# A layout change: five attention weights stored by partition in DRAM

**Profiler page.** One profiled execution on the slowest core, in us unless ns is written; L12 is line 12 of the kernel. 1 busy time (PEld: TensorE's weight loads), 2 busy tenths in 40 slices (PEclk: granted clock), 3 DMA queues, 4 the chain that ended last, 5 costly groups with the idle time before them and its releaser, 6 DMA issues.

```text
span 2616.0 us, 41242 instructions; the slowest of 8 cores (2611.7 to 2616.0 us)
## 1 busy us (share of the span) xinstructions
PE 2552.3 (98%) x12486; PEld 1170.8 (45%) x12486; DVE 1662.1 (64%) x2284; ACT 1259.1 (48%) x1811; POOL 81.6 (3%) x123
## 2 busy tenths in 40 slices
PE   5999999999999999999999999999999999999998
PEld 2444444444444444444444444444444444444443
DVE  2555456777777775657657657657667667657544
ACT  2355554544445443553553653653653653653542
POOL 1000000000000000000000000000000000000000
PEclk8999999999999999999999999999999999999999
DMA  9555544554555413224324324324423423423322
GB/s 181 132 188 178 172 150 127 160 145 141 144 157 163 135 45 102 93 92 141 115 98 136 121 94 139 124 93 133 129 93 126 137 90 120 146 86 121 117 86 93
DMA packets 108420, 329.96 MB, mean 126 GB/s; under 512 B 8626, under 2 KB 25266, under 8 KB 100018
## 3 DMA queue, kind: packets, MB, share of 16 engines
q1 hardware_dynamic: 80706, 235.06, 28.3%
q0 software_dynamic: 27504, 92.28, 12.8%
HBM read 272.78 MB, written 65.01 MB: 129 GB/s over the span
## 4 chain that ended last, share of the span: by engine, by line
PE 90%; issue 3%; DVE 2%; ACT 2%; DMA 1%; DVEq 0%; POOL 0%; ACTq 0%; POOLq 0%
PE pb L594 25%; PE pv L563 12%; PE pb L521 8%; PE pb L458 8%; PE pb L493 8%; PE psm L563 8%; PE stsq L563 8%; PE pb L469 8%; DMA prep<-wk_n 1%; PE pv L508 1%; PE pv L480 1%; PE pb L424 1%; DVE acc L1219 1%; ACT t L845 0%; DVE xop L1037 0%
## 5 line engine op out<-in xcount | busy, mean ns | idle before, releaser
L594 PE MATMUL pb<-hop,wur 128*128 128x512 bf16 x3584 | 790.4, 379 | 16.3 <-DVE acc L1219 16.3
L594 PEld LDWEIGHTS pb<-hop,wur 128*128 128x128 fp8e4 x3584 | 349.9, 98 | 444.0 <-issue 29.6
L563 PE MATMUL pv<-xop,wur 128*128 128x512 f16 x1536 | 386.2, 379 | 1.1 <-DVE t L1158 0.2
L563 PE MATMUL psm<-xop,wur 128*128 128x512 f16 x1024 | 262.6, 379 | 1.3 <-ACT t L873 1.1
L563 PE MATMUL stsq<-xop,wur 128*128 128x512 f16 x1024 | 262.8, 379 | 0.0
L493 PE MATMUL pb<-xns,wgs 128*128 128x512 bf16 x1024 | 240.9, 381 | 0.0
L563 PEld LDWEIGHTS pv<-xop,wur 128*128 128x128 fp8e4 x1536 | 146.2, 97 | 189.1 <-issue 21.1
L458 PE MATMUL pb<-xns,wa 128*128 128x512 bf16 x1024 | 225.3, 381 | 1.8 <-ACT wa L733 0.9
L521 PE MATMUL pb<-qs,wos 128*128 128x512 bf16 x1024 | 226.4, 379 | 0.2 <-DVE qs L1115 0.2
L469 PE MATMUL pb<-wvs,xns 128*128 128x512 bf16 x1024 | 223.6, 379 | 0.0
L1181 DVE TENSOR_TENSOR hop<-hop,h 128x512 bf16<-128x512 bf16 x128 | 54.4, 425 | 220.4 <-ACT h L816 220.4
(11 more groups left out here) (126 smaller groups left out, 2905.8 us busy)
## 6 DMA issues: line engine op xcount, KB each, us to landing
wur<-wq SPq DMA_DIRECT2D x256, 448.0 KB, 3.6
stg<-wu_t SPq DMA_DIRECT2D x64, 1024.0 KB, 5.5
xf<-x_t SPq DMA_DIRECT2D x64, 512.0 KB, 4.4
out_t<-acc POOLq DMA_DIRECT2D x31, 1024.0 KB, 6.7
xmid<-xmo SPq DMA_DIRECT2D x16, 1024.0 KB, 10.0
xr<-xmid POOLq DMA_DIRECT2D x32, 512.0 KB, 6.2
wq<-wt POOLq DMA_DIRECT2D x32, 448.0 KB, 5.6
xb<-xmid POOLq DMA_DIRECT2D x7, 2048.0 KB, 21.1
```

What stands on the lines that cost most here:

```text
L563: mm = e.matmul(bank[:], w[:, OP[P], kc, :], xop[:, OP[P], kc, :], start=(P in (1, 2, 5) and kc == 0), stop=(kc == 3), skip_group_check=True)
L594: mm = e.matmul(bank[:], wur[unit_2(q, k // 4) % RING][:, OP[P], k % 4, :], hop[:, k, OP[P], :], start=(P in (1, 2, 5) and k == 0), stop=( ...
```

**Starting point.**

- median of three runs: 2617.82 us (2616.95 to 2618.06)
- the profiled execution's own time: 2617.63 us
- its span, slowest core: 2616.0 us
- spans of the eight cores: 2611.7 to 2616.0 us
- granted TensorE clock, mean by core: 0.994 to 0.997
- TensorE (matmul) busy: 2552.3 us, 98%
- VectorE busy: 1662.1 us, 64%
- ScalarE busy: 1259.1 us, 48%
- software DMA queue: 27504 packets, 92.28 MB, 12.8% of 16 engines
- hardware DMA queue: 80706 packets, 235.06 MB, 28.3% of 16 engines

**Reference program.**

```python
# attention, on x = layernorm(x)
Q = x @ W_q.T;  K = x @ W_k.T;  V = x @ W_v.T
decay = sigmoid(log_decay[0])
mask = where(diff >= 0, decay ** diff, 0)              # inside chunks of 32 positions
S = einsum('bncd,bnkd->bnck', Qc, Kc) * mask
O = einsum('bnck,bnkd->bncd', S, Vc).reshape(B, T, D)
gate = sigmoid(x @ W_g.T)
out = gate * O @ W_o.T + x
# feed-forward, on x = layernorm(x)
h = gelu(einsum('bsd,fd->bsf', x, ternary(W1)) + b1)
out = einsum('bsf,df->bsd', h, ternary(W2)) + b2
# the layer
x = x + attention(layernorm(x));  x = x + feed_forward(layernorm(x))
```

**Patch.** The host stores each of the five weights as 128 rows of 8 x 1024 values: row p holds, one after the other, the rows p, 128 + p, ..., 896 + p of the matrix. The SBUF tiles, the order of the transfers and all that computes stay as they are. A partition's part of one transfer of W_q or W_k was two runs of 4 KB and is now one of 8 KB; that of W_v, W_g and W_o was eight runs of 4 KB and is now one of 32 KB.

```diff
-    wq_n = nc.dram_tensor("wq_n", [D, D], F32, kind="ExternalInput")
+    wq_n = nc.dram_tensor("wq_n", [128, DC * D], F32, kind="ExternalInput")
...
             for c in range(4):
-                src = [[D, 128], [128 * D, 2], [1, D]]
-                e.dma_start(wqn[:, 2 * c:2 * c + 2, :], bass.AP(wq_n, 2 * c * 128 * D, src)).then_inc(s_wqk[c], 16)
-                e.dma_start(wkn[:, 2 * c:2 * c + 2, :], bass.AP(wk_n, 2 * c * 128 * D, src)).then_inc(s_wqk[c], 16)
+                src = [[DC * D, 128], [D, 2], [1, D]]
+                e.dma_start(wqn[:, 2 * c:2 * c + 2, :], bass.AP(wq_n, 2 * c * D, src)).then_inc(s_wqk[c], 16)
+                e.dma_start(wkn[:, 2 * c:2 * c + 2, :], bass.AP(wk_n, 2 * c * D, src)).then_inc(s_wqk[c], 16)
             for nm, dst, src in (("wv", wvs, wv_t), ("wg", wgs, wg_t), ("wo", wos, wo_t)):
-                e.dma_start(dst[:], bass.AP(src, 0, [[D, 128], [128 * D, DC], [1, D]])).then_inc(s_w[nm], 16)
+                e.dma_start(dst[:], bass.AP(src, 0, [[DC * D, 128], [D, DC], [1, D]])).then_inc(s_w[nm], 16)
...
+def _by_partition(w):
+    return np.ascontiguousarray(w.reshape(DC, 128, D).transpose(1, 0, 2).reshape(128, DC * D))
...
-        "wq_n": np.ascontiguousarray(np.asarray(L0_attn_W_q, np.float32)),
+        "wq_n": _by_partition(np.asarray(L0_attn_W_q, np.float32)),
...
-        "wv_t": np.ascontiguousarray(np.asarray(L0_attn_W_v, np.float32).T),
+        "wv_t": _by_partition(np.asarray(L0_attn_W_v, np.float32).T),
```

**Forecast.** TensorE was taken to bound the kernel, with the loads on the path only at the start. 0 us for run cost, 1 us off for the last pair and nothing for W_v gave 2617.8 - 1 = 2616.8 us, range 2610 to 2623.

**Outcome.** Slower: a run takes 1.3% more time than it did.

The kernel became slower: the ratio of after to before is 1.0126, 95% interval 1.007 to 1.0183. Before took 2617.04 us in this comparison. In five of the eight recorded executions of after the cores of one die (in the profiled one not that of core 5) ran at a lower granted clock, so the plain median of 2731.18 us says little: the three undisturbed ones took 2640.84, 2642.88 and 2642.95 us, 24 to 26 us or 1.0% more than before, and one of 2674.46 us lifts the ratio above that.

A forecast was written before the change was run, and what follows sets the result against it.

The forecast's parts named there:

- TensorE sets the time, and what the start loses is carried to the end: Whole kernel: TensorE is busy for 98% of the span, so a gain or loss at the start carries over one for one.
- Longer runs save nothing in transfer: Weight loads: 4 KB runs already go at the rate of 8 KB runs, about 21 GB/s an engine; 0 us booked.
- The queues take turns by packet: Loads at the start: if so, x's share falls from a third to a fifth, first weight pairs some 2 us sooner each.
- x's 2 MB were to go ahead of most of the last pair of W_q and W_k: Start of the kernel: that pair therefore gains less than the first pairs, and TensorE gives some back; 1 us off booked.
- Crowding by 32 KB runs: Loads of x: pieces come 10 us later, TensorE stops about 6 us, 2624 us; slower by over 0.2% got chance 0.13.
- VectorE's sums and the statistics: Behind x's loads: if x came 10 us later, these would stop TensorE for about 6 us.

**Why the prediction was wrong.**

The prediction was 2616.8 us, 1 us less than before, with 2623 us at the worst; the measured loss was 24 to 26 us. The main cause: the first sub-block of x, 2 MB in packets of 2 KB on another queue, was held up by the long runs of the weights, so that its last piece landed at 64.1 us instead of 37.3, and TensorE stood still for 20.8 us behind it. (These and all times within the kernel are those of core 5.) With the change W_q and W_k come in runs of 8 KB and W_v, W_g and W_o in runs of 32 KB, all in place of 4 KB. That the run length does it is shown by the kernel that kept the new addresses but cut the runs back to 4 KB: 2620.1 us, x there at 38.0 us. That the 32 KB runs do most of it, once 8 KB runs have made x late enough to meet them, is shown by three others. With the 8 KB runs for W_q and W_k alone the kernel took 2625.2 us, with the 32 KB runs for W_v, W_g and W_o alone 2617.0, and with both, but W_v, W_g and W_o issued only after x had landed, 2619.3, against 2641 to 2643 for the whole change.

Point by point:

- **TensorE sets the time, and what the start loses is carried to the end.** Right. The projection by wa (W_q^T W_k, the product that TensorE forms at the start) began at 88.66 us instead of 65.76, 22.9 us later, and that core's span grew by 21.0 us. It adds up: the 40 matmuls that follow the product's first six tiles began 21.6 us later and took 10.08 us instead of 8.80.
- **Longer runs save nothing in transfer, since 4 KB runs already go at 21 GB/s an engine.** Nearly right. The software queue took 69.4% of 16 engines for 90 us, 999 us, where it had taken 71.3%, 1027 us, 2.7% less for the same bytes. W_v landed 8.5 us sooner, at 55.7 us instead of 64.2, having been issued 1.5 us sooner, and nothing waited for it.
- **The queues take turns by packet.** This mechanism was right. From 50 to 60 us after, 107 packets of the weights and 107 of x's queue went; from 19 to 23.3 us before it was 252 and 255. The times fit too, as an estimate. At the 21 GB/s on each of 16 engines, 336 GB/s, a piece of x of 0.52 MB with an equal number of packets of weight needs 1.57 MB or 4.7 us beside 4 KB runs, 2.62 MB or 7.8 us beside 8 KB and 8.9 MB or 27 us beside 32 KB. Measured from piece to piece: 4.3 and 4.7 us before; 7.0 and 10.3 us after; and 22.6 us for the last piece after, which met some 8 KB runs first. The last piece before doesn't fit: it took 9.3 us, twice the sum, with 736 packets of weights and only 165 of x's queue from 28 to 37.3 us, so turns of one packet each don't account for it. What does stays open. The Trainium skill, DMA: Bandwidth & Descriptors, section Queues, rings and completion order, says that each DMA engine goes round-robin between the queue rows that have work and switches only between packets. The trace agrees, by the 107 packets beside 107, with the whole 32 KB run as one packet.
- **The step that failed: x's 2 MB were to go ahead of most of the last pair of W_q and W_k, which gave 1 us off.** Before, x was complete 7.0 us ahead of that pair; after, it came 21.4 us behind it. The turns were worked out for the weights' gain and not for x's loss. By the same sum x's pieces come 8 us apart beside 8 KB runs, so the fourth is still under way when W_q and W_k are through (42.7 us), and the first 32 KB runs then cost it up to 27 us. The kernel with the 8 KB runs alone had all of x at 46.0 us, the one with the whole change at 64.1. Crowding by 32 KB runs stood in the prediction only as the unlikely way out, with x 10 us late and 6 us lost; x was 26.8 us late and cost 20.8 us of standing still.
- **What waits for x: the prediction named VectorE's sums and the statistics.** Wrong place. In ScalarE's program the squares of x stand ahead of the evictions (copies out of the PSUM banks) of the product's first six tiles, and it ran them in that order, the squares from 64.25 us and the evictions from 67.87. The seventh tile needs one of their banks, so TensorE stops there, ahead of the statistics. Before, the first eviction ran at 46.15 us and the two squares take 3.7 us, so x could come until 42.4 us and was 5 us early; at 64.17 us it was 21.8 us too late, and the matmuls began 21.6 us late. Those 5 us of slack could be read from the trace of before.

**What to carry to other kernels.**

Here a longer run was a longer packet, and each packet of x waited for one of them: 107 beside 107 while x's last piece was on its way. Before coalescing a bulk load, list what else is in flight beside it, how small its packets are, and which engine's program waits for it: x had 5 us of slack here and came 27 us later. Two remedies were measured: hold the bulk load back until the small urgent one has landed (2619.3 us with one wait), or keep all the weights' runs at 4 KB (2617.0 us as before, 2620.1 at the new addresses). None of the layouts tried was faster than before, so the longer runs won nothing that this kernel could use.

**What the runs showed of the hardware that was not expected.**

- A cast transfer with contiguous runs of 32 KB went as one packet per run: 1584 packets for 1408 runs and 176 completions, and the packets of another queue took turns with them one for one, so that 0.5 MB in packets of 2 KB took 22.6 us.
- 8 KB runs for W_q and W_k cost 8 us alone, 32 KB runs for the other three weights 0 us alone, and both together 24 us, since the first make x late enough to meet the second.
- The standing still has a tail: TensorE's granted clock was 0.54 from 50 to 60 us and 0.50, the level of 1.2 GHz, from 60 to 70 us, so that the 40 matmuls behind it took 10.08 us instead of 8.80.
